# Reciprocal roots moved to GpSimd in five of nine units, and two norms interleaved

## The chip, the cores and the metric

The kernel runs on one core of a Trainium2 chip. The metric is the device time of one execution in microseconds (us). A profiled execution gives the trace from which all rows below are read. Engines: PE is TensorE (PEld its weight loads), DVE VectorE, ACT ScalarE, POOL GpSimd, SP SyncE.

## What is computed

Token ids, 8 sequences of 1024, go through a small language-model tower of width 64. `_layernorm` subtracts the mean and divides by the root of the variance plus 1e-5.

```python
h = tok(x)                                   # tanh of two embeddings times a weight
h = h + attention(_layernorm(h))             # softmax(q q^T / 8) q, one head
h = h + experts8(_layernorm(h))              # gelu layer of 256, the best of 8 experts
h = h + ssm(_layernorm(h))                   # 1x1, silu, 5-tap convolution, batch norm, silu, scan, 1x1
h = h + moe(_layernorm(h))                   # router's best 2 of 64 experts, relu layer of 128
```

## The kernel before

Every engine has one written-out stream of instructions, and the streams meet at semaphores. A sequence is 8 tiles (T) of 128 tokens, with 64 columns (D). The four norms of a sequence are its stages 0 (attention), 1 (the 8 experts), 2 (ssm) and 3 (router). Work goes in units: unit q, from 0 to 8, takes sequence q from its attention to its 8 experts (`front`), the sequence before it (`prev`) through the ssm to the router's logits (`back`), and the sequence after it through the embedding and its first norm (`pre`). All the rest, the 64-expert layer in two halves, is done behind the units; the routing of the first half stands between units 6 and 7.

VectorE's order in a unit: the stage-2 norm of prev; the two best router logits of the sequence before prev (`top_two`: 8 maxima, 8 searches for their indices, 2 copies); the convolution; the context of the attention; the scan; the one-hot rows of the next sequence; the stage-1 norm; `add_ssm`, which ends with the stage-3 norm; `first_rows`, the stage-0 norm of the next sequence, which waits for ScalarE's tanh; the gate's maximum, the router's logits, the gate's choice; `select`, the products and sums over the expert tiles; `add_experts`.

A norm (`layernorm`, L1041 to L1064) is a sum, the deviations, their squares, the sums of these (each in two halves of 4 tiles), one step to variance plus epsilon (L1049, 128x8), nine small dependent steps on 128x8 that make the reciprocal root (L1052 to L1062: a seed by integer arithmetic, then two corrections), and the scaling (L1063). `split` writes the scaled rows as two fp16 parts into `xs` and tells TensorE (`xn_ready`). `halves` issues an operation for tiles 0 to 3 and 4 to 7; `step` waits for each operation's end.

TensorE's order in a unit: the scores and weighted sums of the attention, with the stage-2 transposes and the ssm's first layer between them; the context turned (L775); the ssm's output (L831, and L835 behind the scan); the stage-1 transposes (L699) and the hidden layer (L710); the embedding of the next sequence (L720); the gate's logits for tiles 0 to 3 (L793); the stage-3 transposes; the logits for tiles 4 to 7; expert tile 0 (L804); the router (L710); expert tiles 1 to 3; the stage-0 transposes of the next sequence; expert tiles 4 to 7. ScalarE takes the transposed rows out of PSUM (L546), and does exponentials, gelu, silu and the tanh of the next sequence (L551), which follows the embedding.

GpSimd makes constants, one power for the batch norm (L482), splits the 64 experts' weights (L493, L497) until about 149 us, and then scatters and gathers rows for the 64-expert layer. The first scatter waits for the routing of the first half.

`h`, `xn`, `xs` and `gst` have two buffers, by the parity of the sequence; `xc` and `acc` are one each.

Of the kernel before, what the change touches and what calls it, by code (L numbers as in the profile page):

```python
# [59 lines left out]
def lm_tower(nc, a, out):  # L60
    ctx = ExitStack()
    with ctx:
        def sb(name, shape, dt=F32):
            return ctx.enter_context(nc.sbuf_tensor(name, shape, dt))

        def sem(name):
            return ctx.enter_context(nc.semaphore(name))
# [165 lines left out]
        tok_mm, s_ready, pv_done = sem("tok_mm"), sem("s_ready"), sem("pv_done")  # L233
        h_ready, flog_ready, d_ready = sem("h_ready"), sem("flog_ready"), sem("d_ready")
        selt_mm, bd_ready, u_ready = sem("selt_mm"), sem("bd_ready"), sem("u_ready")
        mout_read = sem("mout_read")
# [20 lines left out]
        SJ = 2 * T  # L257
        LAST = SEQS - 1
        HALF = T // 2

# [31 lines left out]
        def parity(g):  # L292
            return g.n % 2
# [168 lines left out]
        def _(pool):  # L462
# [15 lines left out]

            pool.wait_ge(consts, 8)
            pool.tensor_copy(ident16[:, :], ident[:, :]).then_inc(consts, 1)  # L480
# [20 lines left out]


# [165 lines left out]
        def _(pe):  # L668
            pe.wait_ge(consts, 9)
            pe.wait_ge(w_loaded, 16 * N_SETUP_LOADS)  # L670
# [280 lines left out]
        def _(dve):  # L951
# [78 lines left out]
            dve.wait_ge(decay_ready, 1)  # L1030
            dve.wait_ge(consts, 9)
            step(dve.tensor_tensor(fold[:, :], ident[:, 0:D], ident[:, D:P], ALU.add))
# [6 lines left out]

            def layernorm(src, s):  # L1040

                alone(dve)
                step(dve.tensor_reduce(stat[:, 0, :], src, AX, ALU.add))
                halves(lambda t: dve.scalar_tensor_tensor(xc[:, t, :], bc(stat[:, 0, t].unsqueeze(2), [P, HALF, D]), -1.0 / D,
                                                          src[:, t, :], ALU.mult, ALU.add))
                halves(lambda t: dve.tensor_tensor(xn[s][:, t, 0:D], xc[:, t, :], xc[:, t, :], ALU.mult))  # L1046
                halves(lambda t: dve.tensor_reduce(stat[:, 1, t], xn[s][:, t, 0:D], AX, ALU.add))
                all_done()
                step(dve.tensor_scalar(stat[:, 1, :], stat[:, 1, :], 1.0 / D, LN_EPS, ALU.mult, ALU.add))  # L1049
                x, y, t_, v = (stat[:, k, :] for k in (1, 2, 3, 5))  # L1050
# [12 lines left out]
                halves(lambda t: dve.tensor_tensor(xn[s][:, t, 0:D], xc[:, t, :],  # L1063
                                                   bc(stat[:, 2, t].unsqueeze(2), [P, HALF, D]), ALU.mult))  # L1064

            def split(stage, s):

                halves(lambda t: dve.tensor_copy(xs[s][:, t, 1, :], xn[s][:, t, 0:D]))
                halves(lambda t: dve.tensor_tensor(xs[s][:, t, 2, :], xn[s][:, t, 0:D], xs[s][:, t, 1, :], ALU.subtract))
                if stage > 0:  # L1070
                    dve.sem_inc(xn_ready[stage], 1)  # L1071
                all_done()
                dve.sem_inc(xn_ready[stage], 1)
                if stage == 0:
                    step(dve.tensor_copy(xs[s][:, :, 0, :], xs[s][:, :, 1, :]))
                    dve.sem_inc(xn_ready[stage], 1)
                    step(dve.tensor_copy(xs[s][:, :, 3, :], xs[s][:, :, 2, :]))
                    dve.sem_inc(xn_ready[stage], 1)

            def context(q):  # L1080
# [78 lines left out]
            def add_ssm(q):  # L1159
# [15 lines left out]

            def top_two(q):
# [5 lines left out]
                step(last)  # L1182
                alone(dve)
                for t in range(T):
# [10 lines left out]

            def first_rows(q):
                s = parity(q)
                dve.wait_ge(tanh_done, q + 1)
                layernorm(h[s][:, :, :], s)
                if q.n > 1:  # L1200
                    dve.wait_ge(tr_ready[3], TURNED[3] * (q.n - 1))
                    dve.wait_ge(xn_saved, q.n - 1)
                split(0, s)

            def unit(q, front=True, back=True, pre=True):
                prev, s = q.before(), parity(q)
                if back:
                    layernorm(h[1 - s][:, :, :], 1 - s)
                    split(2, 1 - s)
                if back and 0 < prev.n != LAST - 1:  # L1210
                    top_two(prev.before())
                if back:
# [22 lines left out]
                if back and prev.n in (LAST - 2, LAST):  # L1235
                    top_two(prev)

# [59 lines left out]
            one_hot(Group(None, 0))  # L1297
            first_rows(Group(None, 0))
            unit(Group(None, 0), back=False)
# [59 lines left out]
```

## Time and profile before

| | us |
|---|---|
| median of 3 runs (968.04 to 969.17) | 968.46 |
| the profiled execution | 968.48 |
| its span, first to last instruction | 966.8 |
| TensorE busy in the span | 648.6 (67%) |
| VectorE busy | 610.9 (63%) |
| ScalarE busy | 324.1 (34%) |
| GpSimd busy | 311.6 (32%) |

The span is what the trace covers; the 1.7 us around it are launch and end. Busy shares are means over stages with different limits. Times in the trace count from the span's start.

### The profile page before, as it was taken

The page shows a single profiled execution, that of the slowest core. Times are in us where ns is not written, and L with a number is a line of the kernel's source. Part 1 is how long each engine was busy: PE and PEld are TensorE (multiplying, and loading weights), DVE is VectorE, ACT ScalarE, POOL GpSimd, SP SyncE. Part 2 cuts the span into 40 slices and gives each one's busy share as a digit, 9 for nine tenths or more (in the row PEclk, how much of TensorE's full clock was granted, in tenths as well). Part 3 has the DMA queues.
Part 4 walks back from the last instruction along what each step waited for, and adds up shares of the span by engine and source line. Part 5 has one row for each costly group of instructions (what it writes and reads, how often), then busy time and mean ns, then how long its engine had stood idle before and what let it go on. Part 6 is the DMA issues. An engine that isn't in the chain of part 4 may idle for free.

```text
span 966.8 us, 13912 instructions
## 1 busy us (share of the span) xinstructions
PE 648.6 (67%) x3925; PEld 394.0 (41%) x3925; DVE 610.9 (63%) x1745; ACT 324.1 (34%) x744; POOL 311.6 (32%) x292
## 2 busy tenths in 40 slices
PE   0364694997988979879785657842579979990000
PEld 0223333636445355354451116331267767870000
DVE  3426979888888889888887867667832212225121
ACT  0232161363453543733541343021224434440000
POOL 1026661000000000000000067740067767766774
PEclk9986795896997969969877676855579989995555
DMA  2973220000000000000000002010135545653111
GB/s 47 374 169 66 43 44 22 0 2 22 1 10 13 1 22 1 1 1 1 1 1 0 1 22 111 26 39 0 17 77 130 130 113 125 131 119 79 36 37 39
DMA packets 80764, 50.17 MB, mean 52 GB/s; under 512 B 54592, under 2 KB 73408, under 8 KB 79552
## 3 DMA queue, kind: packets, MB, share of 16 engines
q1 hardware_dynamic: 72512, 40.99, 16.5%
q0 software_dynamic: 8192, 8.40, 3.8%
q8 instruction: 35, 0.57, 0.3%
q14 instruction: 25, 0.20, 0.1%
HBM read 17.87 MB, written 23.10 MB: 42 GB/s over the span
## 4 chain that ended last, share of the span: by engine, by line
PE 50%; DVE 22%; POOL 13%; issue 9%; ACT 3%; SPq 1%; DMA 1%; DVEq 0%; POOLq 0%; ACTq 0%
PE wide L804 12%; PE wide L710 7%; POOL idx_all L522 6%; POOL xs_dram L510 6%; PE outp L741 6%; PE outp L933 3%; PE wide L731 3%; PE wide L733 3%; PE outp L835 3%; PE outp L793 3%; PE trp L699 2%; DVE xn L1046 2%; DVE gst L1156 2%; DVE ht L1148 2%; PE trp L775 1%
## 5 line engine op out<-in xcount | busy, mean ns | idle before, releaser
L510 POOL DMA_INDIRECT xs_dram<-xn_all,x_rows x128 | 126.4, 987 | 509.6 <-DVEq L1281 471.2
L804 PE MATMUL wide<-ffn_wd,ht 128*128 128x512 f32 x256 | 125.0, 641 | 1.9 <-DVEq L1129 1.9
L1324 DVE TENSOR_TENSOR ering<-outp,idx_all 128x64 f32<-128x64 f32 x256 | 39.6, 218 | 125.7 <-PE outp L933 106.5
L660 ACT ACTIVATE ht<-wide,moe_b 128x128 f32<-128x128 f32 x256 | 73.0, 368 | 113.8 <-PE wide L710 113.8
L699 PE MATMUL trp<-ident,xs 128*128 128x128 f16 x384 | 35.4, 250 | 94.0 <-DVEq L1071 47.6
L546 ACT ACTIVATE xt<-trp 128x512 f16<-128x512 f16 (+1 forms) x56 | 34.2, 656 | 188.4 <-PE trp L699 188.4
L710 PE MATMUL wide<-ering,moe_w 128*128 128x128 f16 x768 | 83.2, 233 | 0.2
L933 PE MATMUL outp<-moe_w,ht 128*128 x512 | 71.3, 284 | 9.3 <-DVEq L1314 8.5
L710 PEld LDWEIGHTS wide<-ering,moe_w 128*128 x768 | 66.5, 101 | 20.5 <-issue 2.6
L804 PEld LDWEIGHTS wide<-ffn_wd,ht 128*128 128x128 f32 x256 | 50.0, 203 | 56.3 <-issue 51.4
L699 PEld LDWEIGHTS trp<-ident,xs 128*128 128x128 f16 x384 | 27.9, 112 | 108.5 <-issue 108.0
L522 POOL DMA_INDIRECT idx_all<-ys_dram,y_rows x64 | 63.7, 996 | 26.1 <-issue 19.2
L933 PEld LDWEIGHTS outp<-moe_w,ht 128*128 128x128 f32 x512 | 63.3, 195 | 17.1 <-issue 10.6
L522 POOL DMA_INDIRECT xn_all<-ys_dram,y_rows x64 | 60.4, 944 | 22.2 <-issue 19.2
L731 PE MATMUL wide<-hots,xt 128*128 128x512 f16 x128 | 52.7, 412 | 5.8 <-DVEq L1274 4.6
L733 PE MATMUL wide<-hots,xt 128*128 128x512 f16 x128 | 52.3, 409 | 0.0
L1120 DVE TENSOR_TENSOR gst<-wide,selp 128x512 f32<-128x512 f32 x64 | 42.4, 685 | 13.0 <-PE wide L804 11.8
L1148 DVE SCALAR_TENSOR_TENSOR ht<-up,ssm_taps,ht 128x512 f32<-128x512 f32 x64 | 48.5, 831 | 0.0
L558 ACT ACTIVATE ering<-wide 128x512 f32<-128x512 f32 x64 | 37.4, 597 | 32.9 <-PE wide L733 32.9
L1336 DVE TENSOR_TENSOR idx_all<-idx_all,gates 128x512 f32<-128x512 f32 x8 | 5.6, 700 | 66.5 <-DMA idx_all<-ys_dram,y_rows 66.3
L493 POOL CAST moe_w<-h_all 128x2048 bf16<-128x2048 f32 x12 | 23.9, 1988 | 67.7 <-DMA h_all<-in_L_ffn_W 67.2
L1124 DVE TENSOR_REDUCE xca<-gst 128x64 f32<-128x512 f32 x64 | 40.6, 677 | 0.0
(207 smaller groups left out, 1200.2 us busy)
## 6 DMA issues: line engine op xcount, KB each, us to landing
xs_dram<-xn_all SPq DMA_DIRECT2D x8, 1024.0 KB, 15.0
ys_dram<-ering SPq DMA_DIRECT2D x64, 128.0 KB
idx_all<-idx_dram SPq DMA_DIRECT2D x8, 512.0 KB, 5.3
h_all<-in_L_ffn_W SPq DMA_DIRECT2D x8, 512.0 KB, 7.3
xs_dram<-xn_all,x_rows POOLq DMA_INDIRECT x128
idx_all<-in_L_ffn_b SPq DMA_DIRECT2D x1, 2048.0 KB
out<-h_all SPq DMA_DIRECT2D x8, 256.0 KB, 2.6
ering<-xs_dram SPq DMA_TRANSPOSE x64
```

The source lines that it names most:

```text
L510: pool.indirect_dma_start(out=xs_dram[half][:, :], out_offset=bass.IndirectOffsetOnAxis(ap=x_rows[half][:, k, t:t + 1], axis=0), in_=xn_al ...
L522: pool.indirect_dma_start(out=yg[half][:, k, t, :], out_offset=None, in_=ys_dram[half][:, :], in_offset=bass.IndirectOffsetOnAxis(ap=y_row ...
L660: last = act.activation(hbt[u][:, j * P:(j + 1) * P], wide[u][:, j * P:(j + 1) * P], ACT.Relu, bias=moe_b1[:, bass.ds(e, 1)])
L699: last = pe.transpose(trp[turn_bank(k)][:, :].bitcast(F16)[:, j * P:(j + 1) * P], rows_, ident16[:, :])
L710: last = pe.matmul(out_, moving if weights_move else w, w if weights_move else moving, start=(part == 0), stop=(part == PARTS - 1))
L731: pe.matmul(wide[i % 4][:, :], xt[s][:, m * P:(m + 1) * P], xt_high[s][:, g * 512:(g + 1) * 512], start=True, stop=False)
L733: pe.matmul(wide[i % 4][:, :], xt[s][:, m * P:(m + 1) * P], xt_low[s][:, g * 512:(g + 1) * 512], start=False, stop=True).then_inc(s_ready, 1)
L741: pe.matmul(outp[s if g == 0 else 1 - s][half, :], xn[s][:, m, 0:D], exps[i % 8], start=(m < 2), stop=(m >= T - 2)).then_inc(pv_done, 1)
L804: last = pe.matmul(wide[t % 4][:, :], ht[:, parity(q), c, t * P:(t + 1) * P], ffn_wd[:, c, :, :].rearrange("p d e -> p (d e)"), start=(c = ...
L933: last = pe.matmul(outp[o][:, j * D:(j + 1) * D], hbt[u][:, j * P:(j + 1) * P], moe_w2[:, bass.ds(e, 1), :].rearrange("p a n -> p (a n)"), ...
L1120: return dve.tensor_tensor(dtmp[s][:, t % 2, :, :], wide[t % 4][:, :].rearrange("p (d e) -> p d e", d=D), bc(selp[s][:, t, :].unsqueeze(1) ...
L1148: dve.scalar_tensor_tensor(dst, src, tap, dst, ALU.mult, ALU.add))
```

## The change

In units 2 to 6 the reciprocal root of each of the four norms is one GpSimd instruction, variance plus epsilon to the power of -0.5 (128x8), asked for by `var_ready` and answered by `root_ready`. While it is away VectorE does other work: at stage 2 the eight maxima, at stage 1 the searches and copies (so `top_two` leaves its place between the stage-2 norm and the convolution). The stage-3 norm of prev and the stage-0 norm of the next sequence are taken apart and alternate: deviations of the one, deviations of the other, scaling and split of the one, scaling and split of the other. Units 0, 1, 7 and 8 keep the nine steps and their order. For this the first norm gets its own statistics (`stat0`), keeps its deviations in `acc`, and writes the other buffer of `xs`; the router's rows lie in `gst`; and the waits that protect `xs` are others.

```diff
+        stat0 = sb("stat0", [P, 3, T])
+        neg_half = sb("neg_half", [P, T])
+        ROOT_UNITS = range(2, LAST)
...
+            pool.memset(neg_half[:, :], -0.5).then_inc(consts, 1)
...
+            for n in range(len(ROOT_UNITS)):
+                for k, st in enumerate((stat, stat, stat, stat0)):
+                    pool.wait_ge(var_ready, len(LN) * n + k + 1)
+                    pool.tensor_tensor(st[:, 2, :], st[:, 1, :], neg_half[:, :], ALU.pow).then_inc(root_ready, 1)
...
-                        rows_ = xs[parity(q)][:, t, first:first + 2, :].rearrange("p k d -> p (k d)")
+                        rows_ = xs[parity(q) ^ (stage == 0)][:, t, first:first + 2, :].rearrange("p k d -> p (k d)")
...
+            def root_asked():
+                roots[0] += 1
+                dve.sem_inc(var_ready, 1)
+                return roots[0]
+
+            def root_there(n):
+                dve.wait_ge(root_ready, n)
...
+            def layernorm(stage, q, meanwhile=None):
+                s = parity(q)
+                deviations(h[s][:, :, :], xc, normalized(s), stat)
+                n = root_asked() if meanwhile else root(stat)
+                if meanwhile:
+                    meanwhile()
+                    root_there(n)
+                scaled(xc, normalized(s), stat)
+                split(stage, normalized(s), s)
...
-                layernorm(h_all[:, q.tiles(), :], s)
-                split(3, s)
+            def router_deviations(q):
+                deviations(h_all[:, q.tiles(), :], xc, router_rows(q), stat)
+
+            def router_norm(q):
+                scaled(xc, router_rows(q), stat)
+                split(3, router_rows(q), parity(q))
...
-            def first_rows(q):
+            def first_deviations(q):
                 s = parity(q)
                 dve.wait_ge(tanh_done, q + 1)
-                layernorm(h[s][:, :, :], s)
-                if q.n > 1:
-                    dve.wait_ge(tr_ready[3], TURNED[3] * (q.n - 1))
-                    dve.wait_ge(xn_saved, q.n - 1)
-                split(0, s)
+                deviations(h[s][:, :, :], acc, normalized(s), stat0)
+
+            def first_norm(q):
+                s = parity(q)
+                scaled(acc, normalized(s), stat0)
+                if q.n > 0:
+                    dve.wait_ge(tr_ready[1], TURNED[1] * q.n)
+                split(0, normalized(s), 1 - s)
...
+                pool_roots = q.n in ROOT_UNITS
+                if back and q.n < SEQS:
+                    dve.wait_ge(tr_ready[0], TURNED[0] * (q.n + 1))
                 if back:
-                    layernorm(h[1 - s][:, :, :], 1 - s)
-                    split(2, 1 - s)
+                    layernorm(2, prev, (lambda: top_values(prev.before())) if pool_roots else None)
...
                 if front:
-                    layernorm(h[s][:, :, :], s)
-                    split(1, s)
+                    layernorm(1, q, (lambda: top_indices(prev.before())) if pool_roots else None)
                 if back:
                     add_ssm(prev)
-                if pre:
-                    first_rows(q.after())
+                    router_deviations(prev)
+                if pool_roots:
+                    router_root = root_asked()
+                    first_deviations(q.after())
+                    first_root = root_asked()
+                    root_there(router_root)
+                    router_norm(prev)
+                    root_there(first_root)
+                    first_norm(q.after())
```

## Rows read from the trace of the kernel before

**Rows 1.** The page's chain that ended last, by engine.
```profile
PE 50%; DVE 22%; POOL 13%; issue 9%; ACT 3%; SPq 1%; DMA 1%; DVEq 0%; POOLq 0%; ACTq 0%
```

**Rows 2.** Busy time by stretch: unit 2, PE, PEld, DVE, ACT, POOL, granted clock.
```profile
200.50:263.60 63.10, 54.91 (x318) 30.67 (x317) 55.21 (x167) 30.47 (x60) 0.00 (x0) 0.86 0.04 9
```

**Rows 3.** The chain in order of time, unit 2: start, length, what.
```profile
223.54 3.67 PE outp L835 x16
227.22 3.96 issue
```

**Rows 4.** VectorE in order of time: start, length, line; units 2, 3, 6.
```profile
219.25 0.17 DVE L1084 TENSOR_TENSOR stat<-rowsum 128x8 f32<-128x8 f32 x1 [1.29 <-PE trp L775]
...
227.50 0.17 DVE L1049 TENSOR_SCALAR stat<-stat 128x8 f32<-128x8 f32 x1
...
229.52 0.76 DVE L1063 TENSOR_TENSOR xn<-xca,stat 128x256 f32<-128x256 f32 x2
...
236.08 0.17 DVE L1049 TENSOR_SCALAR stat<-stat 128x8 f32<-128x8 f32 x1
...
240.20 0.69 DVE L1043 TENSOR_REDUCE stat<-h 128x8 f32<-128x512 f32 x1 [0.26 <-DVE xs L1069]
...
243.12 0.17 DVE L1049 TENSOR_SCALAR stat<-stat 128x8 f32<-128x8 f32 x1
...
270.64 1.11 DVE L1181 MAX8 v<-up 128x8 f32<-128x64 f32 x8 [0.24 <-DVE xs L1069]
...
273.80 0.17 DVE L1188 CAST top_idx<-i 128x16 f32<-128x16 uint32 x1
274.92 0.88 DVE L1147 TENSOR_SCALAR ht<-up,ssm_taps 128x512 f32<-128x512 f32 x2 [0.95 <-ACT up L590]
...
490.24 0.17 DVE L1049 TENSOR_SCALAR stat<-stat 128x8 f32<-128x8 f32 x1
```

**Rows 5.** TensorE in order of time, units 2, 3 and 6.
```profile
231.18 1.01 PE L699 MATMUL trp<-ident,xs 128*128 128x128 f16 x8 [3.96 <-issue]
...
240.74 0.61 PE L699 MATMUL trp<-ident,xs 128*128 128x128 f16 x8
241.18 1.90 PE L793 MATMUL outp<-ffn_wg,ht 128*128 128x8 f32 x16
242.94 1.96 PE L804 MATMUL wide<-ffn_wd,ht 128*128 128x512 f32 x4
...
252.88 7.08 PE L804 MATMUL wide<-ffn_wd,ht 128*128 128x512 f32 x16
...
270.72 0.62 PE L699 MATMUL trp<-ident,xs 128*128 128x128 f16 x8
...
305.39 3.37 PE L804 MATMUL wide<-ffn_wd,ht 128*128 128x512 f32 x4
...
485.21 1.09 PE L699 MATMUL trp<-ident,xs 128*128 128x128 f16 x8 [3.96 <-issue]
...
494.05 0.64 PE L699 MATMUL trp<-ident,xs 128*128 128x128 f16 x8
```

**Rows 6.** ScalarE's tanh, units 2 and 6.
```profile
239.15 0.60 ACT L551 ACTIVATE h<-outp 128x512 f32<-128x512 f32 x1 [0.71 <-PE outp L720]
...
492.47 0.60 ACT L551 ACTIVATE h<-outp 128x512 f32<-128x512 f32 x1 [0.71 <-PE outp L720]
```

**Rows 7.** GpSimd's one power and a subtraction, and VectorE beside the latter.
```profile
17.54 0.58 POOL L482 TENSOR_TENSOR ssm_bn<-ssm_bn 128x1 f32<-128x1 f32 x1 [14.79 <-DVE ssm_bn L1003]
...
69.44 4.11 POOL L497 TENSOR_TENSOR h_all<-h_all,moe_w 128x2048 f32<-128x2048 f32 x1
...
68.58 5.25 DVE L1044 SCALAR_TENSOR_TENSOR xca<-stat,h 128x256 f32<-128x256 f32 x2
```

**Rows 8.** A stretch of unit 3 (columns of rows 2); unit 7's chain.
```profile
306.00:307.00 1.00, 1.00 (x3) 0.48 (x2) 0.79 (x4) 0.83 (x1) 0.00 (x0) 0.50 0.00 0
...
602.79 3.23 PE outp L793 x16
```

More of the change, by code:

```diff
@@ L477, in _ @@
                       allow_small_or_imprecise_dtypes=True).then_inc(consts, 1)
-            pool.wait_ge(consts, 8)
+            pool.wait_ge(consts, 9)
             pool.tensor_copy(ident16[:, :], ident[:, :]).then_inc(consts, 1)
@@ L668, in _ @@
         def _(pe):
-            pe.wait_ge(consts, 9)
+            pe.wait_ge(consts, 10)
             pe.wait_ge(w_loaded, 16 * N_SETUP_LOADS)
@@ L1030, in _ @@
             dve.wait_ge(decay_ready, 1)
-            dve.wait_ge(consts, 9)
+            dve.wait_ge(consts, 10)
             step(dve.tensor_tensor(fold[:, :], ident[:, 0:D], ident[:, D:P], ALU.add))
@@ L1038, in _, with deviations, root @@
             SH = [P, T, D]
-            def layernorm(src, s):
+            roots = [0]
+            def deviations(src, c, squares, st):
                 alone(dve)
-                step(dve.tensor_reduce(stat[:, 0, :], src, AX, ALU.add))
-                halves(lambda t: dve.scalar_tensor_tensor(xc[:, t, :], bc(stat[:, 0, t].unsqueeze(2), [P, HALF, D]), -1.0 / D,
+                step(dve.tensor_reduce(st[:, 0, :], src, AX, ALU.add))
+                halves(lambda t: dve.scalar_tensor_tensor(c[:, t, :], bc(st[:, 0, t].unsqueeze(2), [P, HALF, D]), -1.0 / D,
                                                           src[:, t, :], ALU.mult, ALU.add))
-                halves(lambda t: dve.tensor_tensor(xn[s][:, t, 0:D], xc[:, t, :], xc[:, t, :], ALU.mult))
-                halves(lambda t: dve.tensor_reduce(stat[:, 1, t], xn[s][:, t, 0:D], AX, ALU.add))
+                halves(lambda t: dve.tensor_tensor(squares[:, t, :], c[:, t, :], c[:, t, :], ALU.mult))
+                halves(lambda t: dve.tensor_reduce(st[:, 1, t], squares[:, t, :], AX, ALU.add))
                 all_done()
-                step(dve.tensor_scalar(stat[:, 1, :], stat[:, 1, :], 1.0 / D, LN_EPS, ALU.mult, ALU.add))
-                x, y, t_, v = (stat[:, k, :] for k in (1, 2, 3, 5))
+                step(dve.tensor_scalar(st[:, 1, :], st[:, 1, :], 1.0 / D, LN_EPS, ALU.mult, ALU.add))
+            def root_asked():
[4 more added lines that the diff above has]
+                dve.wait_ge(root_ready, n)
+            def root(st):
+                x, y, t_, v = st[:, 1, :], st[:, 2, :], stat[:, 3, :], stat[:, 5, :]
                 step(dve.tensor_scalar(y.bitcast(I32), x.bitcast(I32), -0.5, float(RSQRT_SEED), ALU.mult, ALU.add))
@@ L1062, in layernorm, with scaled, split @@
                 step(dve.scalar_tensor_tensor(y, t_, 1.5, y, ALU.add, ALU.mult))
[L1063 to L1069, printed above, removed]
+            def scaled(c, dst, st):
+                halves(lambda t: dve.tensor_tensor(dst[:, t, :], c[:, t, :], bc(st[:, 2, t].unsqueeze(2), [P, HALF, D]), ALU.mult))
+            def split(stage, src, s):
+                halves(lambda t: dve.tensor_copy(xs[s][:, t, 1, :], src[:, t, :]))
+                halves(lambda t: dve.tensor_tensor(xs[s][:, t, 2, :], src[:, t, :], xs[s][:, t, 1, :], ALU.subtract))
                 if stage > 0:
@@ L1078, in split, with normalized @@
                     dve.sem_inc(xn_ready[stage], 1)
+            def normalized(s):
+                return xn[s][:, :, 0:D]
+            def layernorm(stage, q, meanwhile=None):
[7 more added lines that the diff above has]
+                split(stage, normalized(s), s)
             def context(q):
@@ L1166, in add_ssm, with router_rows @@
                 dve.sem_inc(mout_read, 1)
-                layernorm(h_all[:, q.tiles(), :], s)
-                split(3, s)
+            def router_rows(q):
+                return gst[:, 1 - parity(q), 0:T * D].rearrange("p (t d) -> p t d", d=D)
+            def router_deviations(q):
[3 more added lines that the diff above has]
+                split(3, router_rows(q), parity(q))
             def logits(q):
@@ L1174, in logits, with top_values @@
                                        bc(moe_br[:, :].unsqueeze(1), [P, T, EX]), ALU.add))
-            def top_two(q):
+            def top_values(q):
                 s = parity(q)
@@ L1182, in top_two, with top_indices @@
                 step(last)
+            def top_indices(q):
+                s = parity(q)
                 alone(dve)
@@ L1194, in one_hot @@
                 dve.sem_inc(hot_ready, 1)
-            def first_rows(q):
+            def first_deviations(q):
                 s = parity(q)
                 dve.wait_ge(tanh_done, q + 1)
-                layernorm(h[s][:, :, :], s)
-                if q.n > 1:
-                    dve.wait_ge(tr_ready[3], TURNED[3] * (q.n - 1))
-                    dve.wait_ge(xn_saved, q.n - 1)
-                split(0, s)
+                deviations(h[s][:, :, :], acc, normalized(s), stat0)
+            def first_norm(q):
+                s = parity(q)
+                scaled(acc, normalized(s), stat0)
+                if q.n > 0:
+                    dve.wait_ge(tr_ready[1], TURNED[1] * q.n)
+                split(0, normalized(s), 1 - s)
             def unit(q, front=True, back=True, pre=True):
                 prev, s = q.before(), parity(q)
+                pool_roots = q.n in ROOT_UNITS
+                if back and q.n < SEQS:
+                    dve.wait_ge(tr_ready[0], TURNED[0] * (q.n + 1))
                 if back:
-                    layernorm(h[1 - s][:, :, :], 1 - s)
-                    split(2, 1 - s)
+                    layernorm(2, prev, (lambda: top_values(prev.before())) if pool_roots else None)
                 if back and 0 < prev.n != LAST - 1:
-                    top_two(prev.before())
+                    if not pool_roots:
+                        top_values(prev.before())
+                    if not pool_roots:
+                        top_indices(prev.before())
                 if back:
@@ L1220, in unit @@
                 if front:
-                    layernorm(h[s][:, :, :], s)
-                    split(1, s)
+                    layernorm(1, q, (lambda: top_indices(prev.before())) if pool_roots else None)
                 if back:
                     add_ssm(prev)
-                if pre:
-                    first_rows(q.after())
+                    router_deviations(prev)
[7 more added lines that the diff above has]
+                    first_norm(q.after())
+                else:
+                    if back:
+                        root(stat)
+                        router_norm(prev)
+                    if pre:
+                        first_deviations(q.after())
+                        root(stat0)
+                        first_norm(q.after())
                 if front:
@@ L1235, in unit @@
                 if back and prev.n in (LAST - 2, LAST):
-                    top_two(prev)
+                    top_values(prev)
+                    top_indices(prev)
             def route(half):
@@ L1297, in _ @@
             one_hot(Group(None, 0))
-            first_rows(Group(None, 0))
+            first_deviations(Group(None, 0))
+            root(stat0)
+            first_norm(Group(None, 0))
             unit(Group(None, 0), back=False)
```

1 line of the change is left out of this document (added).

## The prediction

> **What bounds the kernel now.** I read the chain that ended last first, then one unit on VectorE, TensorE and ScalarE in order of time, then GpSimd. The chain is half TensorE and less than a quarter VectorE, although the two are about equally busy in a unit [rows 1, 2]; so a VectorE microsecond is worth something only where TensorE waits for it. GpSimd does nothing in these units [rows 2].
>
> A steady unit goes like this. VectorE comes to the attention context 1.29 us before TensorE has it, and to the convolution 0.95 us before ScalarE has its input [rows 4]: in the first third of a unit VectorE waits for others. From the context on it leads: context, scan, one-hot, the norm before the expert layer. TensorE ends the SSM output, stands 3.96 us, and begins the stage-1 transposes at 231.18 [rows 3, 5], 1.66 us after that norm's scaling begins at 229.52 [rows 4]. I call this instant t. From t on TensorE is the bound until the next context. It comes to the stage-3 transposes (the router's rows) at t+9.56 in unit 2 and t+8.84 in unit 6 and doesn't wait there, and comes to the next unit's stage-2 transposes at 270.72, when VectorE's rows have just been ready (270.64 less the 0.24 gap) [rows 4, 5]. The period of a unit is (485.21 - 231.18) / 4 = 63.5 us [rows 5].
>
> So VectorE sets the pace in one piece, from the context to the stage-1 rows, and has two other dates to keep: stage-2 rows, with some tenths to spare, and stage-3 rows.
>
> **The change, part by part.**
>
> *Nine steps less in four norms.* From the end of L1049 (227.67) to the scaling (229.52) a root takes 1.85 us [rows 4]. Four of them, 7.4 us, leave VectorE in each of units 2 to 6. What that is worth is decided norm by norm.
>
> *Stage 2.* The maxima (1.11 us, with the gaps about 1.3) take the place of 1.85 us [rows 4]. The rows are ready 0.5 us sooner, TensorE comes no sooner: nothing gained. With the searches gone too, VectorE only waits longer for the convolution's input, which comes through TensorE and ScalarE: nothing. This holds as long as GpSimd answers within 1.85 us; past that the excess delays the stage-2 transposes.
>
> *Stage 1.* Here VectorE is the bound. The searches and their two copies run from 271.75 (270.64 + 1.11) to 273.97 (273.80 + 0.17), 2.22 us [rows 4], and they come from a place where VectorE waited anyway into the one where TensorE waits for it. In place of 1.85 us: **+0.37 us** a unit, more if the root is longer than 2.2 us.
>
> *Router and first norm.* This is the large term. Today the router's norm is finished before the first norm is begun, so the first norm finds its tanh ready: VectorE asks for it at 240.20, the tanh ended at 239.75 (239.15 + 0.60) [rows 4, 6]. After the change first_deviations stands between router_deviations and router_norm, and it begins with the wait for the same tanh. The tanh needs the embedding, which TensorE does after the hidden layer; nothing moves it forward. VectorE will be there at the end of the router's L1049, 236.25 in unit 2 and 490.41 in unit 6 [rows 4], and the tanh ends at 239.75 and 493.07 [rows 6]: it stands 3.5 and 2.7 us, with the router's scaling, split, logits and all behind it queued on VectorE. Then come the deviations, 240.20 to 243.29, 3.09 us [rows 4], and then the router's scaling and split, 1.66 us to TensorE's start, as at stage 1. So the stage-3 rows are there 3.09 + 1.66 = 4.75 us after the tanh. TensorE wants them 240.74 - 239.75 = 0.99 us after it (unit 6: 494.05 - 493.07 = 0.98) [rows 5, 6]. TensorE stands 4.75 - 0.99 = **3.76 us** in each of the five units, with the second half of the gate's logits, all expert tiles, the router and the next unit's transposes queued behind it. The two roots saved here (3.7 us on VectorE) don't help: VectorE spends the first waiting for the tanh, and the second only brings forward the first norm's rows, which TensorE takes after expert tile 3.
>
> *The power on GpSimd.* No row has it at 128x8. The nearest is 128x1, 0.58 us [rows 7]. Below, the eight columns cost no more than one, 0.58; above, each costs it all, 8 x 0.58 = 4.65. I take 1.2 us, an estimate near the lower end, as that row holds the start of the instruction too, and GpSimd's subtraction does 2048 columns in 4.11 us, 2 ns a column [rows 7], so the data adds nothing. At 1.2 us the maxima and the searches hide it, and the router's root hides behind the tanh. The first norm's root doesn't: it is asked for just as the router's scaling, two instructions, starts. VectorE and GpSimd get in each other's way: the pair at 68.58, each reading two tiles, took 5.25 us while GpSimd's subtraction of 4.11 us ran; a pair of that width takes 0.76 otherwise [rows 4, 7]. So this root adds between nothing and its whole length to the stage-3 rows; I take two thirds, **0.8 us**.
>
> The Trainium skill (SBUF — State Buffer, Who interferes with whom) puts it as a lock: a VectorE instruction with two SBUF inputs and a GpSimd instruction that reads SBUF exclude each other for the whole instruction, whichever came second. The rows just named agree. With the lock falling to GpSimd each time the sum below would be 5 x 0.4 = 2 us higher; with no lock at all, 5 x 0.8 = 4 us lower.
>
> *TensorE's clock.* A stop of 3.8 us in the midst of the thin gate logits (8 columns each) costs more than itself. Three of these five units already lose the upper level there: in unit 3 the granted clock is 0.50 (1.2 GHz) at 306, right behind the logits, and the four matmuls of expert tile 0 take 3.37 us, where unit 2 took 1.96 [rows 5, 8]; unit 4 is like unit 2, units 5 and 6 like unit 3. In unit 7 the second half of the logits takes 3.23 instead of 1.90 [rows 5, 8]. Below, the stop lowers nothing more: 0. Above, both are slow in every unit, and some of the next tile. I take both, slow in all five: 1.33 for the logits, and 1.41 for the tile in the two units that are spared today, 1.33 + 1.41 x 2/5 = **1.9 us** a unit.
>
> *At no cost.* The memset and the later count of consts run on GpSimd long before anything needs them (it is idle until 17.54 [rows 7]); if that cover were gone, 0.1 us. The other halves of xs swap their waits: today's wait for the stage-3 transposes ahead of the first split doesn't hold VectorE (no gap of that kind in its rows), and the new one, for the stage-1 transposes, is met a microsecond after t. The new wait at a unit's start is met before the last expert tiles. Units 0, 1, 7 and 8 keep their order of work; GpSimd's scatter begins after the last root. No DMA moves.
>
> **The sum.** 0.37 + 3.76 + 0.8 + 1.9 = 6.83 us a unit, 34 us in five. Against the profiled execution of 968.48 us (its span of 966.8 and 1.7 around it), which is the median of 968.46 to 0.02: **1002.6 us**.
>
> **The rivals.**
>
> *The lower clock doesn't come, or comes where it did.* For it: units 2 and 4 keep the upper level through the same stretch. Against it: they have no stop there. 5 x (0.37 + 3.76 + 0.8) = 25 us, 993. Chance 0.17.
>
> *The root is long.* For it: one column takes 0.58 [rows 7], and eight fit into 1.2 only if each further one costs under 0.09. At 2.5 us the stage-2 rows come 0.7 late, the searches no longer cover it (0.4 more), the router's scaling loses 1.7 instead of 0.8, and the clock term goes to its upper end (0.8 more): 2.7 us more a unit, 1016; at 4.65 about 1057. Chance 0.20.
>
> *VectorE's time counts after all (the other side).* If the tanh is ready before the router's deviations end, VectorE never stands, the stage-3 rows come 3.09 - 1.85 = 1.2 us later than today, and that is covered by what TensorE gains if it has been held by VectorE elsewhere in the unit; then two roots a unit, 3.7 us, come off: 5 x 3.7 = 18.5, 950. It is decided by one number, the tanh's end against the router's last small step: the trace has the tanh 2.7 to 3.5 us later, and the embedding can't move. For it speaks only that VectorE is busy 55 of 63 us [rows 2]. Chance 0.06.
>
> *It doesn't matter.* The stop at the stage-3 transposes is given back later, because the expert tiles wait for VectorE's products. Against it: tiles 4 to 7 run in one piece, 252.88 to 259.96, with no wait in front [rows 5]. What is left would be the 0.37 of stage 1: 970, chance 0.05.
>
> **How the numbers follow.** The forecast has 0.52, and its own range is 996 to 1012 (the power's share 0.4 to 1.2, the clock term 1.0 to 3.3). The bounds of the power and of the clock term reach from 989 (both nothing) to beyond 1030; I give 986 to 1024, which leaves out the other side, no change and the longest roots, together about 0.2. A change of 0.2% (2 us) is about what a measurement of this kernel tells from none. Faster 0.06, same 0.03, slower 0.91.
>
> **What the profile after would show.** In units 2 to 6 a gap on VectorE of 2.5 to 3.5 us ahead of the first norm's first reduction, ended by ScalarE's tanh; on TensorE a gap of 3.5 to 5 us ahead of the stage-3 transposes, ended by VectorE, where there is none now; behind it gate logits near 3.2 us and a granted clock of 0.50; GpSimd's power between 0.6 and 2 us, twenty times; a VectorE instruction of the router's scaling stretched by it; the convolution's wait grown from 1 to about 4 us; a period near 70 us. I am wrong if there is no gap ahead of the stage-3 transposes, or if the period is below 66.

## The result and the profile after

The changed kernel takes **1007.73 us** (median of 4 runs, 1006.61 to 1008.58); the kernel before, run beside it, 968.25. The ratio is 1.0409 (95% interval 1.0391 to 1.0427): 4.1% slower, 39.5 us, 7.9 in each of the five changed units. 1002.6 was predicted, with a range of 986 to 1024. The period of a unit, from the stage-1 transposes of unit 2 to those of unit 6, is (516.63 - 230.65) / 4 = 71.5 us, where before had 63.5 [rows 5]. Of the runs below, one execution of e1 (1015.19 us, granted clock 0.708 where the others have 0.79) and one of b4 (975.03) are slow ones and are left out of the ratios.

First the page of after: busy time by engine, the chain by engine, and GpSimd's new group.

```profile
PE 672.4 (67%) x3925; PEld 413.2 (41%) x3925; DVE 581.0 (58%) x1565; ACT 324.6 (32%) x744; POOL 345.0 (34%) x313
PE 50%; DVE 21%; POOL 12%; issue 9%; ACT 3%; SPq 1%; DMA 1%; DVEq 0%; POOLq 0%; ACTq 0%
...
L510 POOL TENSOR_TENSOR stat<-stat,neg_half 128x8 f32<-128x8 f32 x20 | 32.7, 1637 | 347.7 <-DVEq L1064 347.7
```

VectorE has less to do (581.0 us, 610.9 before) and the kernel is longer. The chain's shares stand almost as before [rows 1]: a table of shares over the whole span doesn't show this loss. TensorE has the same 3925 matmuls and is busy 672.4 us instead of 648.6, so some of them run slower. GpSimd's twenty powers take 1.64 us each.

TensorE in order of time, after, units 2 and 6 (start, length, operation, in brackets the wait in front):

```profile
230.65 1.01 PE L709 MATMUL trp<-ident,xs 128*128 128x128 f16 x8 [4.80 <-issue]
...
237.54 1.93 PE L803 MATMUL outp<-ffn_wg,ht 128*128 128x8 f32 x16
243.47 1.01 PE L709 MATMUL trp<-ident,xs 128*128 128x128 f16 x8 [4.00 <-DVEq L1093]
244.28 3.52 PE L803 MATMUL outp<-ffn_wg,ht 128*128 128x8 f32 x16
247.65 3.76 PE L814 MATMUL wide<-ffn_wd,ht 128*128 128x512 f32 x4
251.21 1.37 PE L720 MATMUL outp<-moe_wr,xt 128*128 128x64 bf16 x24
252.41 5.40 PE L814 MATMUL wide<-ffn_wd,ht 128*128 128x512 f32 x12
...
516.63 1.01 PE L709 MATMUL trp<-ident,xs 128*128 128x128 f16 x8 [4.44 <-issue]
```

The line at 243.47 is the stage-3 transposes, which had no wait before [rows 5]; now TensorE stands 4.00 us for VectorE. What follows is slower than its counterpart there, up to tile 0 and the router's products: the second half of the logits 3.52 where it took 1.90, tile 0 3.76 where it took 1.96. Tiles 1 to 3 take 5.40 as before.

VectorE in order of time, after, unit 2:

```profile
202.06 0.17 DVE L1060 TENSOR_SCALAR stat<-stat 128x8 f32<-128x8 f32 x1
...
204.14 0.76 DVE L1086 TENSOR_TENSOR xn<-xca,stat 128x256 f32<-128x256 f32 x2 [0.56 <-POOL stat L510]
...
210.34 0.88 DVE L1182 TENSOR_SCALAR ht<-up,ssm_taps 128x512 f32<-128x512 f32 x2 [4.37 <-ACT up L600]
...
226.48 0.17 DVE L1060 TENSOR_SCALAR stat<-stat 128x8 f32<-128x8 f32 x1 [0.46 <-DVE stat L1058]
...
228.99 0.76 DVE L1086 TENSOR_TENSOR xn<-xca,stat 128x256 f32<-128x256 f32 x2
...
235.55 0.17 DVE L1060 TENSOR_SCALAR stat<-stat 128x8 f32<-128x8 f32 x1
238.48 0.69 DVE L1054 TENSOR_REDUCE stat<-h 128x8 f32<-128x512 f32 x1 [2.76 <-ACT h L561]
...
241.41 0.17 DVE L1060 TENSOR_SCALAR stat<-stat 128x8 f32<-128x8 f32 x1
241.72 0.80 DVE L1086 TENSOR_TENSOR gst<-xca,stat 128x256 f32<-128x256 f32 x2
```

The router's root is asked for at 235.72, the end of the small step. VectorE then stands 2.76 us for ScalarE's tanh (238.48), works through the first norm's deviations until 241.58, and only then scales the router's rows (241.72). A root on GpSimd takes 204.14 - 202.23 = 1.91 us from VectorE's small step to its scaling, the nine steps took 1.85 [rows 4]. The tanh itself, on ScalarE:

```profile
237.74 0.60 ACT L561 ACTIVATE h<-outp 128x512 f32<-128x512 f32 x1 [0.71 <-PE outp L730]
```

The first norm's power, which runs beside the router's scaling, on GpSimd:

```profile
241.71 1.64 POOL L510 TENSOR_TENSOR stat<-stat,neg_half 128x8 f32<-128x8 f32 x1 [4.22 <-DVEq L1064]
```

TensorE's clock behind the stop, after (us, busy time of PE, PEld, DVE, ACT, POOL, granted clock):

```profile
240.00:242.00 2.00, 0.00 (x0) 0.00 (x0) 1.74 (x6) 0.00 (x0) 0.29 (x1) 1.00 0.00 0
242.00:244.00 2.00, 0.53 (x6) 0.56 (x7) 1.85 (x7) 0.00 (x0) 1.35 (x1) 0.52 0.00 0
244.00:246.00 2.00, 2.00 (x14) 2.00 (x11) 1.87 (x7) 1.91 (x3) 0.00 (x0) 0.50 0.03 8
...
248.00:250.00 2.00, 2.00 (x3) 0.81 (x3) 0.51 (x3) 0.26 (x1) 0.00 (x0) 0.50 0.00 0
252.00:254.00 2.00, 2.00 (x18) 1.25 (x15) 1.29 (x4) 0.00 (x0) 0.00 (x0) 0.93 0.00 0
```

The granted clock is still 1.00 in the first part of the stop, falls towards its end (0.52 from 242 to 244), and is 0.50 (1.2 GHz) through the logits and tile 0, though TensorE is busy all that time; from 252 to 254 it is 0.93 again.

### The profile page after: what moved, and what is told of

Its sections match the earlier page's. It is cut to its first block, busy times and chain, and to the rows that moved or that the text cites. A ratio compares the mean times of both kernels' runs of the same rounds, so it can differ in the third digit from the quotient of the medians.

```text
span 1006.0 us, 13779 instructions
## 1 busy us (share of the span) xinstructions
PE 672.4 (67%) x3925; PEld 413.2 (41%) x3925; DVE 581.0 (58%) x1565; ACT 324.6 (32%) x744; POOL 345.0 (34%) x313
## 4 chain that ended last, share of the span: by engine, by line
PE 50%; DVE 21%; POOL 12%; issue 9%; ACT 3%; SPq 1%; DMA 1%; DVEq 0%; POOLq 0%; ACTq 0%
PE wide L814 12%; PE wide L720 7%; POOL idx_all L532 6%; POOL xs_dram L520 6%; PE outp L751 5%; PE outp L943 3%; PE outp L845 3%; PE wide L741 3%; PE trp L709 3%; PE wide L743 3%; PE outp L803 3%; DVE xn L1057 2%; DVE ht L1183 2%; DVE xca L1055 1%; ACT xt L556 1%
## 5 line engine op out<-in xcount | busy, mean ns | idle before, releaser
L510 POOL TENSOR_TENSOR stat<-stat,neg_half 128x8 f32<-128x8 f32 x20 | 32.7, 1637 | 347.7 <-DVEq L1064 347.7
L814 PE MATMUL wide<-ffn_wd,ht 128*128 128x512 f32 x256 | 131.1, 666 | 1.9 <-DVEq L1164 1.9
L814 PEld LDWEIGHTS wide<-ffn_wd,ht 128*128 128x128 f32 x256 | 52.2, 212 | 58.7 <-issue 53.9
```

The source lines that it names most:

```text
L814: last = pe.matmul(wide[t % 4][:, :], ht[:, parity(q), c, t * P:(t + 1) * P], ffn_wd[:, c, :, :].rearrange("p d e -> p (d e)"), start=(c = ...
```

## The experiments

Twelve kernels ran, each against the kernel before on the same chip; gains between two of them are taken from their ratios. The first four take the change apart, b1, b2 and b4 ask what the units before wait for and b3 what GpSimd does to VectorE, the last four act on the answers.

**e1: the router's norm first again, roots still on GpSimd.**

```
-    router_root = root_asked()
+    root_there(root_asked())
+    router_norm(prev)
     first_deviations(q.after())
-    first_root = root_asked()
-    root_there(router_root)
-    router_norm(prev)
-    root_there(first_root)
+    root_there(root_asked())
     first_norm(q.after())
```

> All roots stay on GpSimd in units 2 to 6, but the router's norm is finished before the first norm begins, as before the change; each of those two roots is simply waited for. If the order is the cause (the tanh wait in front of the router's scaling), TensorE's 4.0 us stop ahead of the stage-3 transposes is gone and with it the slow gate logits; what stays is the searches in the stage-1 norm (+0.5 us a unit) and a round trip of 1.9 us in place of 1.85 twice: 970 to 974. If GpSimd's root (1.64 us, or VectorE held up by it) is the cause, waiting for it openly is no better: 1000 or more.

972.54 us, ratio 1.0053 (1.0039 to 1.0066). The stop is gone (0.31 us is left in unit 5 alone), and with it (1.0409 - 1.0053) x 968 = 34.5 of the 39.5 us. TensorE in e1, unit 2:

```profile
230.61 1.01 PE L709 MATMUL trp<-ident,xs 128*128 128x128 f16 x8 [4.80 <-issue]
...
239.39 0.61 PE L709 MATMUL trp<-ident,xs 128*128 128x128 f16 x8
239.83 1.90 PE L803 MATMUL outp<-ffn_wg,ht 128*128 128x8 f32 x16
```

**e2: the order alone, with the nine steps on VectorE in every norm**, and maxima and searches where they were before.

```
-    router_root = root_asked()
+    root(stat)
     first_deviations(q.after())
-    first_root = root_asked()
-    root_there(router_root)
     router_norm(prev)
-    root_there(first_root)
+    root(stat0)
     first_norm(q.after())
```

> No root on GpSimd at all: nine steps on VectorE everywhere, the maxima and searches where they were before the change; only the router's and the first norm alternate in units 2 to 6 (the router's nine steps ahead of the tanh wait, the first norm's behind the router's split). If the order is the cause: the 4 us stop and the 3 us of lower clock behind it come back in full, 5 x 7.3 = 36, so 1000 to 1006. If GpSimd is the cause: the time of before, 968.

1007.81 us, ratio 1.0406 (1.0391 to 1.0422): the order alone makes the whole loss. That is 2 us above the range that was expected. TensorE in e2, units 2 and 5:

```profile
244.25 1.01 PE L705 MATMUL trp<-ident,xs 128*128 128x128 f16 x8 [3.83 <-DVEq L1089]
245.05 3.52 PE L799 MATMUL outp<-ffn_wg,ht 128*128 128x8 f32 x16
248.43 3.76 PE L810 MATMUL wide<-ffn_wd,ht 128*128 128x512 f32 x4
...
446.71 5.11 PE L716 MATMUL wide<-xt,ffn_w 128*128 128x512 f16 x12 [0.26 <-ACT xt L552]
...
467.85 5.75 PE L810 MATMUL wide<-ffn_wd,ht 128*128 128x512 f32 x12
```

Its stops are shorter than those of after, 3.96 against 4.44 at stage 1 and 3.83 against 4.00 at stage 3, 0.65 us a unit together. But from unit 3 on its hidden layer takes 5.0 to 5.1 us where that of after takes 4.7, and its expert tiles 1 to 3 take 5.7 where those of after take 5.4 to 5.5, which uses up nearly all of it.

**e3: GpSimd's roots at stages 2 and 1 alone**, with the maxima and searches in them; router and first norm as before. Against e1:

```
-    root_there(root_asked())
+    root(stat)
     router_norm(prev)
     first_deviations(q.after())
-    root_there(root_asked())
+    root(stat0)
```

> GpSimd's root with the maxima at stage 2 and with the searches at stage 1 in units 2 to 6; router and first norm as before the change, with nine steps each on VectorE. If only what lies between the context and the stage-1 rows counts, this costs what the searches take beyond the nine steps, 5 x 0.5 = 2.5: 970 to 972, and stage 2 gains nothing. If VectorE's time counts as such: two roots and nothing added, 5 x (0.5 - 0.5 + 1.8) less, 960 to 964.

973.06 us, ratio 1.0058 (1.0046 to 1.007), 1 us above the range that was expected, and as e1: what e1 still loses lies in what the two share, the roots at stages 2 and 1. The stop ahead of stage 1 is 4.45 us here too (3.96 before, [rows 3]; 4.79 in unit 2). These 0.49 us five times are 2.5 of the 5.6 us. Another 2.1 lie in unit 5, 66.2 us long where it was 64.1 before: its stage-3 rows come late, and the logits and tile 0 behind them are slow. Where the rest went is open. TensorE in e3, unit 5:

```profile
431.60 0.72 PE L708 MATMUL trp<-ident,xs 128*128 128x128 f16 x8 [0.36 <-DVEq L1092]
```

**e4: after, with sixteen products that nobody reads on TensorE ahead of the stage-3 transposes**, so that it works through the stop.

```
+    for _ in range(16):
+        pe.matmul(wide[3], ident16, xt_high[...], ...)
     transposes(prev, 3)
```

> The changed kernel, with 16 matmuls of 512 columns (3.4 us, their result is not used) on TensorE in the stop ahead of the stage-3 transposes of units 2 to 6. The stop itself stays, 4.0 us, now mostly filled. If the stop costs more than itself through the lower clock, the gate logits behind it go from 3.4 back to 1.8 us and tile 0 from 3.6 to 1.8: 5 x 3 = 15 less, 991 to 995. If the clock is not part of it: 1007 as before.

991.64 us, ratio 1.0257 (1.0241 to 1.0272). It adds work and gains (1.0409 - 1.0257) x 968 = 14.7 us, 2.9 a unit. TensorE in e4, units 2 and 3:

```profile
239.46 3.61 PE L880 MATMUL wide<-hots,ident 128*128 128x512 f16 x16
243.60 0.72 PE L709 MATMUL trp<-ident,xs 128*128 128x128 f16 x8 [0.53 <-DVEq L1096]
244.16 2.04 PE L803 MATMUL outp<-ffn_wg,ht 128*128 128x8 f32 x16
246.05 3.51 PE L814 MATMUL wide<-ffn_wd,ht 128*128 128x512 f32 x4
...
314.49 1.96 PE L814 MATMUL wide<-ffn_wd,ht 128*128 128x512 f32 x4
```

The rows come no earlier (243.60), but the logits take 2.04 instead of 3.52. Tile 0 comes back to 1.96 in units 3 and 6 but stays at 3.4 to 3.5 in units 2, 4 and 5. So the loss has two parts, the stop and the clock behind it.

**b1: the kernel before with the one-hot matrix drawn up ahead of the convolution**, where VectorE waits anyway.

```
+    if back and pre:
+        one_hot(q.after())
     if back:
         convolution(prev)
...
-    if pre:
+    if pre and not back:
         one_hot(q.after())
```

> The kernel before the change, with the next sequence's one-hot rows (0.75 us, with the gaps 1.0) moved from behind the scan to behind the maxima and searches, where VectorE waits 0.95 us for the convolution's input, in units 1 to 6. If the piece from the context to the stage-1 rows is what VectorE paces, this takes 6 x 1.0 off: 961 to 963. If VectorE's sum of work or the expert tiles pace the unit, moving one operation changes nothing: 968.

970.56 us (964.79 to 973.87, 12 runs), ratio 1.0017 (0.9998 to 1.0035): missed, no gain. The profiled execution is one of the short ones (965.92). In it the stop ahead of stage 1 falls by 0.9 us as expected, but in units 5 and 6 the stage-3 rows are now late, and the logits and tile 0 are slow behind a wait of half a microsecond; in units 2 to 4 TensorE doesn't wait for them. That the longer executions wait so in more units fits this, but no trace shows it. TensorE in b1, unit 5:

```profile
415.69 1.01 PE L699 MATMUL trp<-ident,xs 128*128 128x128 f16 x8 [3.06 <-issue]
...
424.40 0.72 PE L699 MATMUL trp<-ident,xs 128*128 128x128 f16 x8 [0.54 <-DVEq L1071]
424.96 2.77 PE L793 MATMUL outp<-ffn_wg,ht 128*128 128x8 f32 x16
427.58 3.76 PE L804 MATMUL wide<-ffn_wd,ht 128*128 128x512 f32 x4
```

**b2: b1 with six products that nobody reads ahead of the stage-1 transposes.**

```
+    for _ in range(6):
+        pe.matmul(wide[3], ident16, xt_high[...], ...)
     transposes(q, 1, back)
```

> As the one with the early one-hot rows, and 6 matmuls of 512 columns without use (1.3 us at the upper clock level, 2.6 at the lower) on TensorE ahead of the stage-1 transposes of units 1 to 7, inside the stop of about 3 us there. If the stop costs more than itself here too, the hidden layer behind it goes from 4.5 to about 3 us: 6 to 10 us off again, 952 to 957. If the level is not raised by so little work: 962.

975.15 us, ratio 1.0069 (1.0056 to 1.0082): missed, and worse. TensorE in b2, unit 2:

```profile
232.15 2.76 PE L710 MATMUL wide<-xt,ffn_w 128*128 128x512 f16 x12 [0.31 <-ACT xt L546]
...
239.71 0.72 PE L699 MATMUL trp<-ident,xs 128*128 128x128 f16 x8 [1.39 <-DVEq L1074]
...
242.69 3.76 PE L807 MATMUL wide<-ffn_wd,ht 128*128 128x512 f32 x4
```

The hidden layer falls from 5.26 us (unit 2 before) to 2.76; TensorE then arrives early at the stage-3 transposes, stands 1.39 us and pays with tile 0. It does so in all of units 2 to 6 (1.36 to 1.49 us). The date of the stage-3 rows, kept to a few tenths before, takes back what is gained ahead of it, and more.

**b3: after, with a subtraction of 800 columns on GpSimd ahead of the first norm's power**, whose result nobody reads.

```
+    if st is stat0:
+        pool.tensor_tensor(flat[:, 0:800], flat[:, 1024:1824],
+                           flat[:, 0:800], ALU.subtract)
     pool.tensor_tensor(st[:, 2, :], st[:, 1, :], neg_half, ALU.pow)
```

> The changed kernel with a subtraction of 128x800 on GpSimd (about 1.6 us, as long as the power, its result not used) in front of the first norm's root, so that it starts as the router's scaling does. If a GpSimd instruction with tensor inputs holds up every VectorE instruction that reads two tiles, the scaling is late by up to 1.6 us and the stop ahead of the stage-3 transposes grows from 4.0 to about 5.6: 1016. If the power spared the scaling only because it hardly touches memory, that is what is seen; if the two engines do not meet here at all, the stop stays at 4.0 and the time at 1007.

1012.96 us, ratio 1.0468 (1.0442 to 1.0494), between the two times expected. GpSimd in b3, unit 2:

```profile
243.43 1.87 POOL L513 TENSOR_TENSOR ering<-ering 128x800 f32<-128x800 f32 x1 [4.15 <-DVEq L1069]
245.38 1.70 POOL L515 TENSOR_TENSOR stat<-stat,neg_half 128x8 f32<-128x8 f32 x1
```

VectorE in the same stretch:

```profile
243.44 2.48 DVE L1091 TENSOR_TENSOR gst<-xca,stat 128x256 f32<-128x256 f32 x2
...
246.25 0.75 DVE L1096 TENSOR_TENSOR xs<-gst,xs 128x256 f16<-128x256 f32 x2
```

The subtraction stretches VectorE's pair of scalings from 0.80 to 2.48 us, by most of its own length, and the stop grows from 4.00 to 5.67 in all five units. The power of nearly the same length, right behind it, leaves the pair of subtractions beside it at 0.75. The stops grow by 5 x 1.67 = 8.3 us, the time by (1.0468 - 1.0409) x 968 = 5.7: in units 2, 3 and 6 tile 0 takes 3.3 to 3.4 us and the router's products 0.86, less than in after (3.76 and 1.37 to 1.49). So the longer stop costs less behind it; why is open.

**b4: GpSimd's root at stage 1 alone, in units 2 to 6, with the one-hot matrix as its cover.**

```
-    one_hot(q.after())
-    layernorm(1, q)
+    layernorm(1, q, lambda: one_hot(q.after()))
```

> GpSimd's root at stage 1 alone, in units 2 to 6, with the one-hot rows (already on that path) as what VectorE does meanwhile; the maxima and searches, the other three norms and their order as before the change. If what hides a root must come from the path itself, this saves the one-hot rows' 1.0 less the longer round trip (1.9 for 1.85): 5 x 0.9, 963 to 965. If the round trip itself costs (GpSimd held up by the one-hot rows, which are a long VectorE instruction with one input): 968 or more.

968.53 us over 12 runs, six from 960.5 to 964.9 and six from 972.1 to 975.0, ratio 0.9995 (0.996 to 1.003): inconclusive. The profiled run, 975.03, is the longest; the short ones left no trace. In it the stop ahead of stage 1 is 3.0 us in four of the five units (3.96 before), so the saving is made, and the stage-3 rows come late in all five, by 0.28 to 0.45 us, with tile 0 at 3.76 behind them. TensorE in b4, unit 2:

```profile
238.44 0.72 PE L708 MATMUL trp<-ident,xs 128*128 128x128 f16 x8 [0.42 <-DVEq L1092]
```

**c1: after, with TensorE's stage-3 transposes moved behind expert tile 0 and the router's products behind tile 1.** VectorE's order is untouched.

```
-    transposes(prev, 3)
     gate_logits(q, range(HALF, T))
     expert_layer(q, range(1))
+    transposes(prev, 3)
+    expert_layer(q, range(1, 2))
     router(prev, pre)
-    expert_layer(q, range(1, 4))
+    expert_layer(q, range(2, 4))
```

The two texts that follow misname things: the rows of stage 3 are the router's, VectorE's order in c1 is the alternation of after, and in c2 the router's norm comes first, as before.

> The kernel after, with VectorE's order, the router first and the GpSimd roots as they are, but TensorE does not turn the first norm's rows right behind the first four logits: it does the other four logits and expert tile 0 first, and the router's products behind expert tile 1. Theory (what costs is the wait of 4.0 us in each unit at the transposes of stage 3, and the clock that TensorE loses behind it): the second half of the logits (1.8 to 3.5 us) and tile 0 (1.8 to 3.8) now cover most of the wait, 0 to 0.5 us are left of it in each unit, and the time is 966 to 976 us. Rival (the units are long for another reason, as VectorE's longer work or the chain of the router itself, and the wait only shows it): the wait turns up again at another place, and the time stays at 1000 or above.

974.7 us, ratio 1.0093 (1.0066 to 1.012): (1.0409 - 1.0093) x 968 = 31 of the 39.5 us come back by TensorE's order alone, with VectorE's alternation in place. The wait doesn't turn up elsewhere. Of the 9 us that stay, the longer stop ahead of stage 1 is 2.5; the rest isn't taken apart. TensorE in c1, unit 2:

```profile
238.07 3.72 PE L803 MATMUL outp<-ffn_wg,ht 128*128 128x8 f32 x32
241.64 2.70 PE L814 MATMUL wide<-ffn_wd,ht 128*128 128x512 f32 x4
244.14 1.06 PE L709 MATMUL trp<-ident,xs 128*128 128x128 f16 x8
244.99 2.51 PE L814 MATMUL wide<-ffn_wd,ht 128*128 128x512 f32 x4
```

**c2: before's order on VectorE and the nine steps, b1's one-hot, and c1's order on TensorE.** The edits are those of b1 and c1, and against after, the main ones:

```
-    layernorm(1, q, (lambda: top_indices(prev.before())) ...)
+    layernorm(1, q)
-    router_root = root_asked()
+    root(stat)
+    router_norm(prev)
     first_deviations(q.after())
-    first_root = root_asked()
-    root_there(router_root)
-    router_norm(prev)
-    root_there(first_root)
+    root(stat0)
     first_norm(q.after())
```

> The nine steps on VectorE as before and the first norm first, with the one-hot matrix drawn up ahead of the convolution (as in b1) and TensorE's transposes of stage 3 behind expert tile 0 (as in c1). Theory (in b1 the gain of 0.9 us in each unit was lost again because the rows of stage 3 come late by 0.3 to 0.5 us and the clock falls behind that small wait; with a tile ahead of them they aren't late): 956 to 964 us. Rival (the clock of stage 3 is lost by the wait ahead of stage 1 already, whatever stands ahead of the transposes of stage 3): 966 to 974 us, as b1.

960.74 us, ratio 0.9943 (0.9926 to 0.9959): with a tile ahead of the stage-3 transposes the gain that b1 lost stays, 5.5 us, six units by 0.9. No run has TensorE's new order without the early one-hot rows, so that the order gains something by itself is a rival. The traces speak against it: from the stage-1 to the stage-0 transposes units 2 to 6 take 19.9 us on average in c2 and 20.0 before. What is shorter is the stop ahead of stage 1, 3.06 us instead of 3.96; it is 4.43 in unit 5, where the ssm's products in front of it take 2.30 instead of 3.67.

**c3: c2 with b2's six products.**

```
+    for _ in range(6):
+        pe.matmul(wide[3], ident16, xt_high[...], ...)
     transposes(q, 1, back)
```

> c2 with six products that nobody reads ahead of the transposes of stage 1, in the wait there. Theory (both the clock behind stage 1 and the rows of stage 3 count): the hidden layer of the feed-forward part runs nearer to the full clock, the rows of stage 3 are covered, 948 to 958 us. Rival (each gain makes the other date the late one): 962 us or more.

954.75 us, ratio 0.988 (0.9862 to 0.9898). TensorE in c3, unit 3:

```profile
291.52 2.76 PE L716 MATMUL wide<-xt,ffn_w 128*128 128x512 f16 x12 [0.31 <-ACT xt L552]
295.74 3.74 PE L802 MATMUL outp<-ffn_wg,ht 128*128 128x8 f32 x32
...
301.80 1.06 PE L705 MATMUL trp<-ident,xs 128*128 128x128 f16 x8
```

The products that made b2 slower now make it faster: the stage-3 transposes at 301.80 follow without a wait.

**c4: c3 with GpSimd's roots in all four norms of units 2 to 6, VectorE waiting for them.** Against c3, besides the maxima that fill the root of stage 2:

```
-    layernorm(1, q)
+    layernorm(1, q, lambda: None)
-    root(stat)
+    root_there(root_asked())
     router_norm(prev)
     first_deviations(q.after())
-    root(stat0)
+    root_there(root_asked())
```

> The kernel of c3_reordered_filler with GpSimd's roots in all four norms of units 2 to 6: VectorE waits for each root and does nothing in the meantime but the maxima, at stage 2; the searches stay behind stage 2 and the one-hot matrix ahead of the convolution, so stage 1 has nothing put in its path. Theory (a root on GpSimd takes 1.91 us from VectorE's last small step to its scaling, the nine steps 1.85, so that it is worth nothing on the path, and the other norms aren't on it): 5 times 0.06 at stage 1, 954 to 957 us, within 0.2% of c3. Rival (VectorE's busy time counts once the two dates are covered): the maxima off VectorE's idle root at stage 2 and earlier convolutions bring 1 us or more in each unit, 950 us or less.

954.46 us, ratio 0.9866 (0.9844 to 0.9888), the time of c3: roots on GpSimd are worth nothing that can be measured here. c3 and c4 are both 1.2 to 1.3% faster than before.

## Why the prediction held, and where its terms were off

The place, the sign and the main mechanism were right: e1 removes the alternation and 34.5 of 39.5 us go, e2 makes it alone and the whole loss comes. The sum was 6.83 us a unit, 7.9 were measured. Term by term:

- **Stage 2, no gain.** Right, though the rows come 0.06 us later (1.91 instead of 1.85) and not 0.5 sooner. The maxima and 0.56 us of waiting fill the root, TensorE doesn't wait for the rows, and VectorE's convolution then waits 4.37 us where it waited 0.95 [rows 4]; about 4 was predicted.
- **Stage 1, +0.37.** Measured 228.99 - 226.65 = 2.34 instead of 1.85: +0.49, which is the stop's growth from 3.96 to 4.44 in units 3 to 6. (In unit 2 it is 4.80; there VectorE has 0.46 us ahead of L1060, and why is open.) The working took 0.15 for the gap ahead of the searches, which is 0.24, and nothing for the 0.04 behind the copies.
- **The stop ahead of stage 3, 3.76.** Measured 4.00; by the starts, from the logits in front of it to the transposes, TensorE takes 5.93 where it took 1.85 on average before: 4.08. From the tanh's end (238.34) to TensorE's start (243.47) it is 5.13 us where 4.75 was worked out. The deviations take 3.10 as predicted; two gaps of 0.14, ahead of the first reduction and of the scaling, and 0.09 from the scaling to TensorE's start (1.75 instead of 1.66) were not counted. TensorE wanted the rows 1.13 after the tanh, not 0.99.
- **Contention of the power, 0.8: this step failed.** The power is longer than estimated, 1.64 us, not 1.2, and it does run beside the router's scaling, but the scaling takes 0.80 to 0.81 instead of 0.76: 0.04, which is part of that 0.09. The fault was to carry a row of a subtraction over to a power. The Trainium skill (SBUF — State Buffer, Who interferes with whom) has the two engines exclude each other for the whole instruction; the subtraction of b3 comes near to that (2.48), the power beside 0.80 and 0.75 does not, and the measurement decides.
- **TensorE's clock, 1.9: too small.** By the starts of unit 2, the transposes take 0.81 where they took 0.44, the logits 3.37 where they took 1.76; tile 0 takes 3.76 in all five units, where before it had 1.96, 3.37, 1.96, 3.61 and 3.12, 0.96 less on average; the router's products, 1.20 instead of 0.70 in unit 2. From the start of the stage-3 transposes to that of tile 1 this is 9.02 us on average over the five units where it was 5.76 before: 3.26 more. e4, which gives TensorE work in the stop, gets 2.9 back. The working took logits at 1.33 more, where 1.6 was measured, and tile 0 in two units, and nothing for the transposes and the router.

So 0.49 + 4.08 + 3.26 = 7.8 of the 7.9 us. A term too many of 0.8 hid more than half of one too small by 1.4. That the forecast came nearer than its terms is luck.

Of the rivals, *the lower clock doesn't come* fell by the windows and e4. *The root is long* had the right direction (1.64 us) but stays under the 1.85 that would delay anything, save 0.06 of round trip. *VectorE's time counts* fell: the tanh came 2.8 us after VectorE was there, and c4, with the dates covered, shows no worth in the roots either. *It doesn't matter* fell by the period: what TensorE loses in the stop isn't given back later in the unit.

## What to carry to other kernels

Work that is put into a wait must not itself begin with a wait for a later event: here the cover of a 1.6 us root waited 2.8 us for a tanh and put 3.1 us of deviations ahead of rows that TensorE wanted 1 us after that tanh. Before speeding up one date, look which next date its consumer keeps only to some tenths, and give that one slack first: the same two edits lost 0.7% in b2 and gained 1.2% in c3, where TensorE had a tile to do ahead of the rows. And a wait can be mended on the engine that waits: c1 got 31 us back by TensorE's order alone.

## What the runs showed that was not expected

- GpSimd's power on 128x8 takes 1.64 us (128x1: 0.58, [rows 7]), and doesn't slow the VectorE instructions beside it (0.80 and 0.75), while a subtraction of 1.87 us stretches them to 2.48. Why is open.
- A stop of 4.0 us costs nearly as much again by the clock behind it, 2.9 to 3.3 us, although TensorE is busy all through the slow stretch. Behind the stops of 5.67 us of b3 it costs 2.6.
- Work that nobody reads can be worth its place: six products ahead of the stage-1 transposes bring the hidden layer from 3.6 to 4.9 us (c2) down to 2.76 in units 3 to 6 of c3; in unit 2 it stays at 4.65, and why is open.
